# Spreading B by transfers, scan decays in PSUM, and five pipeline stages instead of three, in a four-layer block over 32 sequences

## The chip, the cores and the metric

The kernel runs on one core of one Trainium2 chip. The metric is the time of one execution on the device in microseconds (us), lower is better. A core has TensorE (PE in the profile; its weight loads are PEld), VectorE (DVE), ScalarE (ACT), GpSimd (POOL) and SyncE (SP, which here only issues transfers). Each engine works through its own instructions in program order and waits at semaphores for the others.

## The reference, cut to what matters

The input is 32 sequences of 256 tokens with 128 channels. Each passes four sublayers, and after each of them a residual is added and a layer norm is taken.

```python
# 1 "mixer": selective scan, d = 128 channels, n = 16 states
xs, z = split(x @ W_in);  xs, z = silu(dw_conv(xs)), silu(dw_conv(z))
dt_low, B, C = split(xs @ W_xdbl, [64, 80])
delta = softplus(dt_low @ W_dt + 2 * inv_dt)
h[d,n] = exp(-(n+1) * delta[d]) * h[d,n] + delta[d] * xs[d] * B[n]    # for each token
y[d] = sum_n h[d,n] * C[n] + D * xs[d];  out = concat(y, z) @ W_out + b_out
# 2 mixture of 8 experts: routing weights, silu(x Wg) * (x Wu), Wd, weighted sum
# 3 linear attention with a decay gamma
# 4 retrieval: 4 heads, two lists of 128 keys, top 8 of each, top 8 of the 64 pairs,
#   silu(x . down) * softmax(score) times up, plus a gated MLP
```

## The kernel before, in words

All 32 sequences go through a software pipeline. A sequence b passes three **stages**: `mixer` (sublayer 1), `middle` (2 and 3) and `picks` (4). Time is cut into rounds of `ROUND = 48` slots (line 42). In a round, each stage works on a different sequence; `LEAD` (line 43) says how many slots ahead of picks a stage runs: middle 65, mixer 128. `weave` (line 155) writes the program of an engine: for each slot it calls each stage of that engine with the sequence that is due, and the stage issues what its table has at that slot (`SCAN`, `TURN`, `EXPERT_IN`, `HOT` and so on, lines 49 to 97). A slot has no length; the tables only fix the order in which the instructions of different sequences stand on one engine. Buffers are kept apart by semaphore waits written by hand.

The **mixer** on a sequence: PE turns x to columns (line 804), convolves it as 16 matmuls (809), projects it (816 to 819) and makes dt (823). ACT applies silu (646) and softplus, the latter after a table load (663). DVE makes `delta` (1038) and `du = delta * xs` (1041). Then the inputs of the scan are made token by token: PE turns `du` (827), ACT copies it to `du_t`, and `scan_input` (625) multiplies it on ACT by the B of each token, as 32 ACTIVATEs of 128x128 per sequence (634); PE turns these back into channels (`turn_input`, 794) in the banks `b_ps` and `c_ps`. ACT makes 16 decays `dA = exp(-(n+1) delta)` in a block (678). A scan on DVE (1049) covers two states: it reads `dA` in SBUF and the turned input in PSUM and writes `state`, a ring of four. C is spread over all partitions by a transfer through DRAM (`spread_c`, 514, 2 MB). POOL multiplies each state pair by C (561) and adds the eight products up (567), adds the two halves to `y_sum` (572), and PE closes with ten matmuls (`MIX_OUT`, 842 to 848). The norm runs over DVE (statistics, 1026 to 1031), POOL (577 to 582) and ACT (622).

The **middle** stage turns x1 to columns, makes the routing weights by a long chain of small DVE operations (1064 to 1121), and for each of 8 experts: two pairs of matmuls (871), silu on ACT (705), product on DVE (1129), turning on PE (876), copy to `e_h` on ACT (710), and matmuls into the bank `mid_acc` (888). The attention follows, in `mid[0]`, `mid[1]` and `mid_acc`.

The **picks** stage turns x3, makes similarities (959), and searches on DVE: top 8 (1166), their places (1177), pairs (1186), names of experts (`name_experts`), layout (`lay_out`). Then it makes the dot products with all 2048 experts (969, silu on ACT 745), the MLP, one-hot patterns `hot_hi`, `hot_lo` (1299) and weighted ones `pick` (1314, 1317), spreads them by matmul (925 to 929), multiplies them with the dot products (`coefficients`, 1329) and sums up (939).

Of the kernel before, what the change touches and what calls it, by code (L numbers as in the profile page):

```python
# [87 lines left out]
MLP_IN = (7, 13, 16, 18)
MLP_MUL = (11, 14, 15, 17)
HOT = (14, 23)  # L90
PICKED = (15, 26)
SPREAD = (20, 20, 23, 23, 31, 32, 32, 32)
COEF = (21, 21, 23, 26, 29, 29, 30, 34)
SUM_START = (27, 34)
SUM_EXPERTS = (29, 29, 29, 31, 35, 35, 38, 38)
PICKS_VAR = 39
PICKS_NORM = 43

E_RING = 4
RING = 4  # L100
# [84 lines left out]
def build(nc, d, out):  # L185
    NB = d["x"].shape[0]
    with ExitStack() as ctx:
# [64 lines left out]
        delta = sb("delta", [T])  # L252
        du = sb("du", [T])
        dA = sb("dA", [STATES, T])
        b_tok = sb("b_tok", [H, STATES])
        du_t = sb("du_t", [H, P])
        dBu_t = sb("dBu_t", [2, 2, H, P])
        state = sb("state", [RING, 2 * T])
        state_c = sb("state_c", [2, 2 * T])
# [1195 lines left out]
```

## Time and profile before

| | |
|---|---|
| median of 3 runs | 2219.83 us (2219.22 to 2221.12) |
| the profiled execution: time, span | 2221.2 us, 2219.1 us |
| PE busy | 1931.5 us, 87% |
| DVE busy | 1803.9 us, 81% |
| ACT busy | 1399.1 us, 63% |
| POOL busy | 795.5 us, 36% |

The span is what the trace covers. The busy time of an engine is averaged over the filling of the pipeline, 28 alike rounds of about 65 us, and its emptying; so it is read again over a stretch of whole rounds. PE's idle time is the smallest, DVE's the next.

### The profile page before, as it was taken

To read this page: it belongs to the slowest core of one execution; us is meant where nothing else is said; L and a number is where in the kernel's file an instruction comes from. 1 tells how busy PE (TensorE), PEld (TensorE's weight loads), DVE (VectorE), ACT (ScalarE), POOL (GpSimd) and SP (SyncE) were. 2 spreads that over 40 slices of the span, in tenths; PEclk is the share of its full clock that TensorE was granted. 3 is DMA by queue.
4 is the path that set the end of the run, shared out by engine and by line. 5 is a ranking of instruction groups with operands and counts; after the bars stand their busy time and mean duration, and the time that the engine had idled before them with its cause. 6 is when DMAs were issued, how large, how long until landed. Compare 5 with 4: busy or idle time off the path is not lost.

```text
span 2219.1 us, 43190 instructions
## 1 busy us (share of the span) xinstructions
PE 1931.5 (87%) x14768; PEld 1614.7 (73%) x14768; DVE 1803.9 (81%) x5975; ACT 1399.1 (63%) x3622; POOL 795.5 (36%) x1036
## 2 busy tenths in 40 slices
PE   4568899988889998888999888899988889998886
PEld 2457777777777777777787777778777777777664
DVE  4338888888888888888888888888888888888876
ACT  4556666666666666666666666667666666766332
POOL 3332444332344433234443323444432344442200
PEclk7679999999999999999999999999999999999998
DMA  6111100111110011111001111101111110111000
GB/s 189 41 41 42 44 20 30 42 44 42 44 44 15 35 42 44 42 44 44 11 37 44 44 42 44 44 6 41 44 44 42 44 44 6 41 44 42 1 3 5
DMA packets 33366, 86.87 MB, mean 39 GB/s; under 512 B 4150, under 2 KB 27772, under 8 KB 28796
## 3 DMA queue, kind: packets, MB, share of 16 engines
q1 hardware_dynamic: 32352, 83.91, 10.2%
q8 instruction: 117, 1.92, 0.4%
q14 instruction: 101, 0.83, 0.1%
q10 hardware_dynamic: 796, 0.22, 0.0%
HBM read 79.40 MB, written 4.72 MB: 38 GB/s over the span
## 4 chain that ended last, share of the span: by engine, by line
PE 43%; POOL 15%; ACT 14%; issue 13%; DVE 13%; POOLq 0%; DVEq 0%; ACTq 0%
PE pick_sum L786 12%; POOL y_pair L567 10%; PE pick L786 8%; PE mid L786 7%; PE c_ps L786 7%; PE b_ps L786 4%; DVE hot_lo L1299 3%; POOL state_c L561 2%; PE b_ps L791 2%; DVE dots L1329 2%; PE mid_acc L786 2%; ACT L663 2%; DVE hot_hi L1299 2%; ACT L749 2%; ACT L752 2%
## 5 line engine op out<-in xcount | busy, mean ns | idle before, releaser
L561 POOL TENSOR_TENSOR state_c<-state,c_all 128x512 f32<-128x512 f32 x224 | 285.1, 1273 | 143.0 <-DVE state L1049 143.0
L634 ACT ACTIVATE dBu_t<-du_t,b_tok 128x128 f32<-128x128 f32 x1024 | 318.2, 391 | 1.7 <-DVE hi_names L1402 1.4
L589 POOL TENSOR_TENSOR minus_mean_middle<-zero,mean_var_middle 128x2 f32<-128x2 f32 x64 | 12.5, 195 | 804.2 <-DVE mean_var_middle L1031 804.2
L567 POOL TENSOR_TENSOR y_pair<-y_pair,state_c 128x512 f32<-128x512 f32 x224 | 284.8, 1271 | 17.6
L786 PE MATMUL mid<-moe_gu,x_t 128*128 128x256 f32 x1024 | 254.2, 387 | 5.1 <-ACT e_h L616 3.8
L786 PE MATMUL pick_sum<-w_up,dots 128*128 128x128 f32 x2048 | 252.0, 276 | 2.4 <-DVE dots L1329 2.4
L786 PE MATMUL pick<-x_t,w_down 128*128 128x256 f32 x1024 | 245.7, 388 | 0.0
L786 PEld LDWEIGHTS pick_sum<-w_up,dots 128*128 128x128 f32 x2048 | 238.7, 192 | 2.9 <-DVE dots L1329 2.9
L786 PEld LDWEIGHTS mid<-moe_gu,x_t 128*128 128x128 f32 x1024 | 189.0, 192 | 48.4 <-ACT e_h L616 22.1
L786 PEld LDWEIGHTS pick<-x_t,w_down 128*128 128x128 f32 x1024 | 178.8, 189 | 60.9 <-ACT sim L616 21.0
L1329 DVE TENSOR_TENSOR dots<-pick,dots 128x512 f32<-128x512 f32 x256 | 169.8, 682 | 64.4 <-PE pick L786 63.8
L745 ACT ACTIVATE dots<-pick 128x512 f32<-128x512 f32 x256 | 153.0, 598 | 97.8 <-PE pick L786 97.8
L1049 DVE TENSOR_TENSOR_SCAN state<-dA,b_ps 128x512 f32<-128x512 f32 x128 | 155.7, 1217 | 71.9 <-issue 53.8
L1129 DVE SCALAR_TENSOR_TENSOR e_w<-e_silu,w_tok,mid 128x128 f32<-128x128 f32 x512 | 149.0, 338 | 51.3 <-ACT e_silu L705 50.3
L786 PE MATMUL pick<-pick,hot_lo 128*128 128x64 f16 x4096 | 158.1, 197 | 30.8 <-DVE pick L1317 16.8
L786 PEld LDWEIGHTS pick<-pick,hot_lo 128*128 128x128 f16 x4096 | 143.4, 101 | 56.8 <-DVE pick L1317 26.1
L678 ACT ACTIVATE dA<-delta 128x255 f32<-128x255 f32 x512 | 163.5, 419 | 1.1 <-DVE delta L1038 1.1
L786 PE MATMUL mid_acc<-moe_d,e_h 128*128 128x128 f32 x1024 | 154.0, 278 | 10.5 <-ACT e_h L616 10.5
L1049 DVE TENSOR_TENSOR_SCAN state<-dA,c_ps 128x512 f32<-128x512 f32 x128 | 155.7, 1217 | 7.4 <-issue 7.3
L705 ACT ACTIVATE e_silu<-mid 128x256 f32<-128x256 f32 x256 | 94.5, 382 | 96.0 <-PE mid L786 95.7
L786 PEld LDWEIGHTS mid_acc<-moe_d,e_h 128*128 128x128 f32 x1024 | 136.8, 191 | 19.8 <-ACT e_h L616 16.6
L1299 DVE TENSOR_TENSOR hot_lo<-lo_names,lo 128x4096 f16<-128x4096 f16 x64 | 146.3, 2285 | 0.0
(214 smaller groups left out, 4237.0 us busy)
## 6 DMA issues: line engine op xcount, KB each, us to landing
c_all<-c_dram SPq DMA_DIRECT2D x32, 2048.0 KB, 7.4
x_in<-in_x SPq DMA_DIRECT2D x32, 128.0 KB, 2.1
out<-x SPq DMA_DIRECT2D x32, 128.0 KB, 1.8
w_down<-in_down_t SPq DMA_DIRECT2D x1, 1024.0 KB, 7.2
hot_lo<-in_expert_lo SPq DMA_DIRECT2D x1, 1024.0 KB, 7.6
moe_gu<-in_moe_Wg SPq DMA_DIRECT2D x1, 512.0 KB, 4.5
moe_gu<-in_moe_Wu SPq DMA_DIRECT2D x1, 512.0 KB, 5.9
moe_d<-in_moe_Wd SPq DMA_DIRECT2D x1, 512.0 KB, 7.0
```

The source lines that it names most:

```text
L561: pool.tensor_tensor(product, state[:, c % RING], c_all[:, 2 * c:2 * c + 2].rearrange("p n t -> p (n t)"), ALU.mult)\
L567: pool.tensor_tensor(y_pair[:], y_pair[:], product, ALU.add).then_inc(pair_added.sem, 1)
L634: last = act.activation(dBu_t[:, c % 2, n, h], du_t[:, h], ACT.Copy, scale=b_tok[:, h, 2 * c + n:2 * c + n + 1])
L663: act.preload_act_table_set("natural_log_exp_and_others")
L678: act.activation(dA[:, n, 1:T], delta[:, 1:T], ACT.Exp, scale=-float(n + 1))\
L705: act.activation(e_silu[:, e % 2], mid_tiles[e % 2][:, :, 0], ACT.Silu).then_inc(e_silu_ready.sem, 1)
L745: act.activation(dots[:, 2 * c:2 * c + 2], pick_ps[c % 2][:].rearrange("p (a t) -> p a t", a=2), ACT.Silu).then_inc(dots_ready.sem, 1)
L786: return pe.matmul(dst, lhs, rhs, start=start, stop=stop)
L1049: vec.tensor_tensor_scan(state[:, c % RING], dA[:, 2 * c:2 * c + 2].rearrange("p n t -> p (n t)"), scan_ps[c % 2][:], 0.0, ALU.mult, ALU.a ...
L1129: last = vec.scalar_tensor_tensor(e_w[:, e % 2, h], e_silu[:, e % 2, h], w_tok[:, h, e:e + 1], mid_tiles[e % 2][:, h, 1], ALU.mult, ALU.mult)
L1299: vec.tensor_tensor(hot[:].rearrange("p g (n e) -> p g n e", e=2), names[:].rearrange("p (n e) -> p n e", e=2).unsqueeze(1).broadcast_to(m ...
L1329: vec.tensor_tensor(part, cells, part, ALU.mult).then_inc(coef_ready.sem, 1)
```

## The change

1. **B is spread by transfers.** `save_bc` stores both B and C of a sequence (32 rows) to DRAM, and `spread_bc` brings each back to all partitions in two halves of 1 MB: `b_all` and `c_all`. The turning of `du`, the 32 ACTIVATEs and the 32 turns back on PE per sequence are gone, and so is the small projection that made B per token.
2. **POOL multiplies.** Eight new operations (`B_MUL`) multiply `b_all` by `du` in place, two states each.
3. **Decays in PSUM.** ACT writes the 16 decays, two at a time, into two banks `dA_0` and `dA_1`; a pair waits until the scan before the last has read its bank. The scan reads decays from PSUM and the input from `b_all`, and writes the state over its input. POOL's product with C is written over `c_all`.
4. **Five stages.** `front` (to `delta` and `du`) is split from mixer, and `search` (similarities to the layout of the names) from picks. The leads are now 0, 54, 111, 175 and 215 slots. `x_t`, `xs`, `z`, `delta`, `du`, `x3_t`, `hi_2`, `lo_2`, `p_2` have two copies.
5. **Banks.** `mid_acc` is gone: the experts' sum, the turned x1 and the scores live in `mid[0]` and `mid[1]`, and `e_h` keeps all eight experts, since the sum begins when the last but one has been copied. `b_ps` serves front and `MIX_OUT`.
6. **The order.** All tables and the order of the stages within a slot are new. `MIX_OUT` has its matmul on `y_sum` last.

```diff
-LEAD = dict(picks=0, middle=65, mixer=128)
+LEAD = dict(picks=0, search=54, middle=111, mixer=175, front=215)
...
-SCAN = (18, 19, 23, 28, 30, 34, 35, 37)
-TURN = (16, 19, 22, 26, 28, 33, 35, 36)
...
+B_MUL = (2, 3, 8, 13, 17, 17, 20, 30)
+DECAYS = (6, 10, 12, 16, 17, 26, 29, 30)
+SCAN = (12, 13, 14, 22, 24, 27, 32, 40)
+STATE_C = (25, 26, 34, 34, 34, 40, 40, 44)
...
+            def spread_bc(b, half):
+
+                few = STATES // 2
+                if half == 0:
+                    sp.wait_ge(bc_saved.sem, bc_saved.at(b))
+                if b > 0:
+                    sp.wait_ge(c_used.sem, c_used.at(b - 1, few // 2 * (half + 1)))
+                for start, at, loaded in ((0, b_all, b_loaded[half]), (STATES, c_all, c_loaded[half])):
+                    if start and b > 0:
+                        sp.wait_ge(pair_added.sem, pair_added.at(b - 1, few // 2 * (half + 1) - 1))
+                    sp.dma_start(at[:, half * few:(half + 1) * few],
+                                 bc_dram[b, start + half * few:start + (half + 1) * few].partition_broadcast(P))\
+                        .then_inc(loaded.sem, 16)
...
+                for c in due(B_MUL, slot):
+                    if c == 0:
+                        pool.wait_ge(du_ready.sem, du_ready.at(b))
+                    if c % 4 == 0:
+                        pool.wait_ge(b_loaded[c // 4].sem, b_loaded[c // 4].at(b))
+                    chunk = b_all[:, 2 * c:2 * c + 2]
+                    pool.tensor_tensor(chunk, chunk, du[:, b % 2].unsqueeze(1).broadcast_to([P, 2, T]), ALU.mult)\
+                        .then_inc(b_ready.sem, 1)
...
+                for c in due(DECAYS, slot):
+                    if c == 0:
+                        act.wait_ge(delta_ready.sem, delta_ready.at(b))
+                    if b > 0 or c > 0:
+
+                        act.wait_ge(scanned.sem, scanned.at(b, c - 1))
+                    for n in range(2):
+                        act.activation(dA_ps[c % 2][:, n * T + 1:(n + 1) * T], delta[:, b % 2, 1:T], ACT.Exp,
+                                       scale=-float(2 * c + n + 1)).then_inc(dA_ready.sem, 1)
...
-                    vec.wait_ge(c_used.sem, c_used.at(b, max(c - RING + 1, 0)))
-                    vec.tensor_tensor_scan(state[:, c % RING], dA[:, 2 * c:2 * c + 2].rearrange("p n t -> p (n t)"),
-                                           scan_ps[c % 2][:], 0.0, ALU.mult, ALU.add).then_inc(scanned.sem, 1)
+                    chunk = b_all[:, 2 * c:2 * c + 2].rearrange("p n t -> p (n t)")
+                    vec.tensor_tensor_scan(chunk, dA_ps[c % 2][:], chunk, 0.0, ALU.mult, ALU.add).then_inc(scanned.sem, 1)
```

How the order stands now, at the three places that matter. **DVE**, one-hot patterns of the first half of picks. Before (`hot`, `pick` and `p` belong to picks, `m_h` to its MLP, `dots` to the coefficients):

```order
L1351 TENSOR_TENSOR m_h<-m_silu,pick 128x256 [waits m_silu_ready]
L1299 TENSOR_TENSOR hot_hi<-hi_names,hi 128x2048 [waits spread_done,vector_picks_steps]
L1299 TENSOR_TENSOR hot_lo<-lo_names,lo 128x4096
L1351 TENSOR_TENSOR m_h<-m_silu,pick 128x256 [waits m_silu_ready]
L1314 TENSOR_TENSOR pick<-hot_hi,p 128x32x64 [waits vector_picks_steps]
L1317 TENSOR_TENSOR pick<-hot_hi,p 128x32x64
```

and after (`b_all<-dA,b_all` is a scan; `pair`, `key` and `score` belong to search, now of the next sequence):

```order
L1050 SCALAR_TENSOR_TENSOR b_all<-dA,b_all 128x512 [waits b_ready,dA_ready]
L1299 TENSOR_TENSOR hot_hi<-hi_names,hi 128x2048 [waits spread_done,named]
L1299 TENSOR_TENSOR hot_lo<-lo_names,lo 128x4096
L1129 SCALAR_TENSOR_TENSOR e_w<-e_silu,w_tok,mid 128x128 [waits e_turned,e_silu_ready]
L1129 SCALAR_TENSOR_TENSOR e_w<-e_silu,w_tok,mid 128x128
L1129 SCALAR_TENSOR_TENSOR e_w<-e_silu,w_tok,mid 128x128 [waits e_turned,e_silu_ready]
L1129 SCALAR_TENSOR_TENSOR e_w<-e_silu,w_tok,mid 128x128
L1356 TENSOR_TENSOR m_h<-m_silu,pick 128x256 [waits m_silu_ready] x2
L1186 TENSOR_TENSOR pair<-top 128x256 x2
L1050 SCALAR_TENSOR_TENSOR b_all<-dA,b_all 128x512 [waits b_ready,dA_ready]
L1192 CAST key<-top_i 128x128 [waits vector_search_steps]
```

The patterns have moved between the last two scans of a sequence. **POOL**, the same region: before, the last products of a sequence are followed by the norms and nothing else:

```order
L561 TENSOR_TENSOR state_c<-state,c_all 128x512 [waits pair_added,scanned]
L567 TENSOR_TENSOR y_pair<-y_pair,state_c 128x512 [waits pair_added,c_used]
L572 TENSOR_TENSOR y_sum<-y_pair 128x256 [waits mix_done,pair_added]
L577 TENSOR_TENSOR minus_mean_mixer<-zero,mean_var_mixer 128x2 [waits mix_var]
L578 TENSOR_TENSOR var_eps_mixer<-mean_var_mixer,eps_ln 128x2
```

After, from the multiplication of the last but one pair on:

```order
L565 TENSOR_TENSOR b_all<-b_all,du 128x512
L573 TENSOR_TENSOR c_all<-b_all,c_all 128x512 [waits c_loaded_0,scanned]
L573 TENSOR_TENSOR c_all<-b_all,c_all 128x512 [waits scanned,c_used]
L579 TENSOR_TENSOR y_pair<-c_all 128x512 [waits y_summed,c_used]
L565 TENSOR_TENSOR b_all<-b_all,du 128x512
L573 TENSOR_TENSOR c_all<-b_all,c_all 128x512 [waits scanned]
L582 TENSOR_TENSOR y_pair<-y_pair,c_all 128x512 [waits pair_added,c_used]
L573 TENSOR_TENSOR c_all<-b_all,c_all 128x512 [waits scanned]
```

The first product with C stands behind the seventh multiplication by `du`, so 17 operations of 128x512 follow each other to the end of the sequence. **ACT**, around the decays of the sixth to eighth pair. Before, all 16 decays stood in two rows without a table load of their own:

```order
L678 ACTIVATE dA<-delta 128x255 [waits scanned,delta_ready]
L678 ACTIVATE dA<-delta 128x255 x2
L616 ACTIVATE du_t<-b_ps 128x256 [waits du_turned]
L678 ACTIVATE dA<-delta 128x255 x13
L634 ACTIVATE dBu_t<-du_t,b_tok 128x128 [waits b_ready,b_tok_ready,du_t_ready]
```

After:

```order
L709 ACTIVATE e_silu<-mid 128x256 [waits e_w_ready,gu_done] x2
L684 ACT_TABLE_LOAD
L684 ACTIVATE dA<-delta 128x255 [waits scanned]
L684 ACTIVATE dA<-delta 128x255
L634 ACTIVATE e_h<-mid 128x256 [waits expert_out,e_turned]
L684 ACTIVATE dA<-delta 128x255 [waits scanned]
L684 ACTIVATE dA<-delta 128x255
L757 ACT_TABLE_LOAD [waits peer_done]
L757 ACTIVATE dots<-pick 128x512 [waits dots_done] x2
L634 ACTIVATE e_h<-mid 128x256 [waits expert_out,e_turned]
L634 ACTIVATE x_dbl<-b_ps 96x256 [waits bc_saved,proj_done]
L709 ACTIVATE e_silu<-mid 128x256 [waits e_w_ready,gu_done]
```

The decays now stand in pairs between silus, each with its table load; a whole round holds 10 table loads where it held 4.

## Rows read from the trace of the kernel before

**Rows 1.** The page, busy time of each engine over the span.
```profile
PE 1931.5 (87%) x14768; PEld 1614.7 (73%) x14768; DVE 1803.9 (81%) x5975; ACT 1399.1 (63%) x3622; POOL 795.5 (36%) x1036
```
**Rows 2.** Windows: stretch, length, then PE, PEld, DVE, ACT, POOL busy, clock, DMA.
```profile
0.00:191.00 191.00, 115.36 (x511) 88.97 (x512) 81.20 (x253) 96.82 (x260) 67.72 (x83) 0.75 0.25 79
1000.00:1649.00 649.00, 590.07 (x4607) 497.00 (x4606) 558.19 (x1861) 434.13 (x1129) 248.54 (x320) 0.98 0.10 38
2008.00:2219.00 211.00, 166.98 (x1352) 137.61 (x1350) 157.75 (x513) 85.26 (x198) 32.23 (x56) 0.90 0.04 13
2160.00:2219.00 59.00, 38.14 (x290) 29.31 (x288) 36.33 (x125) 13.42 (x24) 2.46 (x8) 0.84 0.02 5
```
**Rows 3.** Chain that ended last: start, us; convolutions of two sequences 28 rounds apart.
```profile
191.01 4.82 PE c_ps L786 x16
...
2008.43 4.07 PE c_ps L786 x16
```
**Rows 4.** Groups by line: what the change takes away (busy, mean ns | idle before).
```profile
L634 ACT ACTIVATE dBu_t<-du_t,b_tok 128x128 f32<-128x128 f32 x1024 | 318.2, 391 | 1.7 <-DVE hi_names L1402 1.4
...
L791 PE MATMUL b_ps<-ident,dBu_t 128*128 128x128 f32 x512 | 81.1, 283 | 15.4 <-ACT dBu_t L634 14.9 <-DVE state L1049 0.3
L791 PE MATMUL c_ps<-ident,dBu_t 128*128 128x128 f32 x512 | 79.8, 280 | 1.4 <-ACT key_map L616 1.2
...
L786 PE MATMUL c_ps<-w_dbl,xs 128*128 128x16 f32 x128 | 19.8, 268 | 4.7 <-ACT z L646 2.8
...
L791 PE MATMUL b_ps<-ident,du 128*128 128x128 f32 x64 | 13.2, 290 | 9.2 <-DVE du L1041 9.2
```
**Rows 5.** Groups by line: POOL's product, and one of the four table loads.
```profile
L561 POOL TENSOR_TENSOR state_c<-state,c_all 128x512 f32<-128x512 f32 x224 | 285.1, 1273 | 143.0 <-DVE state L1049 143.0
...
L663 ACT ACT_TABLE_LOAD x32 | 41.1, 1283 | 0.6
```
**Rows 6.** Transfers: the spreading of C, KB, median us from issue to landing.
```profile
c_all<-c_dram SPq DMA_DIRECT2D x32, 2048.0 KB, 7.4
```
**Rows 7.** Timelines of ACT and DVE, a middle round: operations that chain (a) repeats.
```profile
1084.19 0.60 ACT L745 ACTIVATE dots<-pick 128x512 f32<-128x512 f32 x1 [0.71 <-PE pick L786]
...
1092.99 0.38 ACT L705 ACTIVATE e_silu<-mid 128x256 f32<-128x256 f32 x1 [0.48 <-PE mid L786]
...
1087.64 0.07 DVE L1177 MATCH_VALUE_LOAD top_i<-top,sim 128x8 f32 x1
...
1089.46 0.74 DVE L1186 TENSOR_TENSOR pair<-top 128x256 f32<-128x256 f32 x2
...
1094.06 0.58 DVE L1129 SCALAR_TENSOR_TENSOR e_w<-e_silu,w_tok,mid 128x128 f32<-128x128 f32 x2
```
**Rows 8.** One line, off_center on DVE: ns min/median/max of 32.
```profile
L1070 DVE TENSOR_SCALAR off_center<-inh x32: 174/534/546, 94.0 to 2098.8; 128x16 f32<-128x16 f32 x32
```
**Rows 9.** Timeline, a middle round: that operation beside POOL's product.
```profile
1060.75 1.29 POOL L561 TENSOR_TENSOR y_pair<-state,c_all 128x512 f32<-128x512 f32 x1 [2.60 <-DVE state L1049]
...
1061.53 0.54 DVE L1070 TENSOR_SCALAR off_center<-inh 128x16 f32<-128x16 f32 x1
```
**Rows 10.** Timeline, the filling: a scan with two SBUF operands beside POOL.
```profile
44.75 1.53 POOL L567 TENSOR_TENSOR y_pair<-y_pair,state_c 128x512 f32<-128x512 f32 x1
...
43.58 1.64 DVE L1393 TENSOR_TENSOR_SCAN decay<-m_h,diagonal 128x256 f32<-128x256 f32 x1
45.26 1.10 DVE L1395 COPY decay<-decay 128x128 f32<-128x128 f32 x1
```
**Rows 11.** Timeline of DVE and of POOL in a middle round: where each works alone.
```profile
1035.59 1.22 DVE L1299 TENSOR_TENSOR hot_hi<-hi_names,hi 128x2048 f16<-128x2048 f16 x1
...
1056.76 0.20 POOL L589 TENSOR_TENSOR minus_mean_middle<-zero,mean_var_middle 128x2 f32<-128x2 f32 x1 [21.91 <-DVE mean_var_middle L1031]
```
**Rows 12.** Timeline of DVE, a middle round: first and last operation of a search.
```profile
1081.39 3.17 DVE L1166 MAX8 top<-sim 128x8 f32<-128x128 f32 x16
...
1100.77 0.24 DVE L1279 STREAM_TRANSPOSE slot_pt<-slot_p 128x64 f32<-128x64 f32 x1
```

More of the change, by code:

```diff
@@ L88 @@
[L88 to L100, printed above, removed]
+LEAD = dict(picks=0, search=54, middle=111, mixer=175, front=215)
+FIRST_ROUND = (max(LEAD.values()) + ROUND - 1) // ROUND
+PE_ORDER = ("picks", "search", "middle", "mixer", "front")
+ACT_ORDER = ("search", "picks", "middle", "mixer", "front")
@@ new lines @@
+DVE_ORDER = ("picks", "search", "front", "middle", "mixer")
+X_TURN = 0
+CONV = 18
+PROJ = 23
+DT = 33
+DELTA = 40
+B_MUL = (2, 3, 8, 13, 17, 17, 20, 30)
+DECAYS = (6, 10, 12, 16, 17, 26, 29, 30)
+SCAN = (12, 13, 14, 22, 24, 27, 32, 40)
+STATE_C = (25, 26, 34, 34, 34, 40, 40, 44)
+MIX_OUT = 44
+MIX_VAR = 44
+MIX_NORM = 46
+LOGITS = 1
+DISTANCES = 1
+FALLOFF = 6
+WEIGHTS = 2
+EXPERT_IN = (2, 6, 14, 14, 15, 21, 24, 26)
+EXPERT_ACT = (4, 7, 13, 13, 17, 22, 24, 26)
+EXPERT_MUL = (7, 7, 12, 13, 15, 20, 20, 26)
@@ L109 @@
 VEC_MIDDLE = 26
-VEC_PICKS = 81
+VEC_SEARCH = 71
+VEC_PICKS = 9
 def due(places, slot):
@@ L251, in build @@
         dt_pos = sb("dt_pos", [T])
[L252 to L259, printed above, removed]
+        delta = sb("delta", [2, T])
+        du = sb("du", [2, T])
         y_pair = sb("y_pair", [2 * T])
@@ L605, in picks @@
                     pool.tensor_tensor(shift[:], minus_mean[:], rstd[:], ALU.mult).then_inc(pick_rstd.sem, 1)
-            steps = {stage: dict(mixer=mixer, middle=middle, picks=picks)[stage] for stage in DVE_ORDER}
+            steps = {stage: dict(front=front, mixer=mixer, middle=middle, search=search, picks=picks)[stage] for stage in DVE_ORDER}
             weave(steps, -FIRST_ROUND, NB)
@@ L645, in mixer @@
                     for half, dst in ((0, xs), (1, z)):
-                        act.activation(dst[:], c_ps[:, half * T:(half + 1) * T], ACT.Silu,
+                        act.activation(dst[:, b % 2], b_ps[:, half * T:(half + 1) * T], ACT.Silu,
                                        bias=conv_b[:, half:half + 1]).then_inc(xz_ready.sem, 1)
@@ L771, in _ @@
             act.wait_ge(consts_vec.sem, consts_vec.at(0))
-            steps = {stage: dict(mixer=mixer, middle=middle, picks=picks)[stage] for stage in ACT_ORDER}
+            steps = {stage: dict(front=front, mixer=mixer, middle=middle, search=search, picks=picks)[stage] for stage in ACT_ORDER}
             weave(steps, -FIRST_ROUND, NB)
@@ L999, in _ @@
             pe.wait_ge(consts_pool.sem, consts_pool.at(0))
-            steps = {stage: dict(mixer=mixer, middle=middle, picks=picks)[stage] for stage in PE_ORDER}
+            steps = {stage: dict(front=front, mixer=mixer, middle=middle, search=search, picks=picks)[stage] for stage in PE_ORDER}
             weave(steps, -FIRST_ROUND, NB)
@@ L1348, in picks @@
                     yield from lay_out(b)
+                    own.end()
+            def picks(b, slot):
+                own = vec_c
+                own.at(b)
+                for n in due(COEF, slot):
+                    coefficients(b, n)
+                    yield
                 for j in due(MLP_MUL, slot):
```

395 lines of the change are left out of this document (180 added, 215 removed).

## The prediction

> **What bounds the kernel now.** I read the page first [rows 1]: PE is busy 87% of the span and DVE 81%. Both figures hold the filling and emptying of the pipeline, so the second view is the windows [rows 2]. In ten whole rounds of 64.9 us PE is busy 59.0 us a round, DVE 55.8, ACT 43.4 and POOL 24.9, and TensorE's clock is granted at 0.98. PE has 5.9 us of idle time in a round, DVE 9.1. PE bounds the middle of the run, with DVE 3.2 us behind. The third view, the chain that ended last, gives the pace: the same convolution of two sequences 28 apart starts at 191.01 and at 2008.43 [rows 3], which is 64.9 us a round and 1817 us for 28 rounds. The other 402 us are the filling (191) and the emptying (211), with DVE busy 81 and 158 us [rows 2]. So the time is 28 rounds R + 402, and the questions are what the new R is and what becomes of the 402.
>
> **Taken from PE.** The turns back into b_ps and c_ps, the turn of du and the small projection are 81.1 + 79.8 + 13.2 + 19.8 = 193.9 us [rows 4], over 32 sequences 6.1 us a round. PE falls to 52.9 us.
>
> **Taken from and given to ACT.** The products are 318.2 us [rows 4], 9.9 us a round, and with the copies of du_t and b_tok some 10.5. The order has 10 table loads in a round for 4, each 1.283 us [rows 5]: plus 7.7. ACT stays near 40.6 us. That is no bound by load; what the loads do to the chain of the experts is below. The decays are the same 16 operations with another target. Writing PSUM instead of SBUF might take 0.05 us more or less of each, 0.8 us a round on an engine with some 20 us free: nothing.
>
> **Given to POOL.** Eight operations of 128x512 at 1.273 us [rows 5] are 10.2 us a round: 24.9 + 10.2 = 35.1. POOL is far from a bound, too.
>
> **Transfers.** B doubles 2 MB per sequence that land in 7.4 us [rows 6]. The first halves may start when four products of the sequence before are done, some 15 slots (20 us) ahead of the first multiplication, and the second halves when the eighth is, 20 slots before they are read. Cost nothing; the cover is gone only if POOL's last product slips by over 10 us. The store of a finished sequence stands between the two halves on SP; it waits for a sequence five back, which is done by then.
>
> **DVE keeps all its work.** Its operations are the same ones: scans of one PSUM and one SBUF operand as before, search, patterns, coefficients. So DVE is the next bound, at 55.8 us and some 0.7 us of gaps between small dependent steps that no stage fills: 56.5.
>
> **Waits that DVE will still have.** I followed one round through the new order with the durations of the trace. Most chains close ahead of DVE, because search is now a sequence ahead of the patterns and front a sequence ahead of the scans. Two don't. (a) The product of the fifth expert: between the product of the third and the silu of the fifth ACT has e_h, a pair of decays, a table load, two dots of 0.60, e_h, x_dbl and the silu of 0.38 [rows 5, 7], 5.1 us and some 1.5 us of hand-overs and matmuls. Meanwhile DVE has sixteen searches, 0.26 us each by the seven between 1087.64 and 1089.46, and the fourth expert's product of 0.58 [rows 7], 4.8 us in all: it waits 1.8 us. (b) The last products of the MLP and the first two coefficients stand behind ACT's softplus group with its load: 0.8 us. Together 2.6; bounds 1 and 6, since a chain over four engines that are 60 to 90% busy is never followed exactly. R would be 59.1 on this alone.
>
> **The lock between DVE and POOL.** This is the term that the order before hides. The operation off_center takes 174 ns where POOL is idle, but 534 ns in the median [rows 8], and its rows show why: it starts while POOL's product runs and ends 0.03 us after it [rows 9]. In the filling, a scan of only 256 columns with both operands in SBUF takes 1.64 us; the POOL operation issued during it takes 1.53 instead of 1.27; and the copy behind takes 1.10 and ends 0.08 us after that POOL operation does [rows 10]. So an operation of one engine can hold up the other for up to a whole operation, 1.27 us, and it hits DVE, the new bound. In the order before this happens to off_center alone, as the patterns run from 1035.59 on, in a stretch in which POOL was idle for 21.9 us up to 1056.76 [rows 11]. Afterwards POOL works 35 us of a round and the patterns stand between the last two scans, where POOL has a row of 17 operations to do. I count 12 exposed operations: hot_hi and hot_lo, two pair, key, score_d and two pick there, and the four of the second half beside the first three multiplications by du. Each pays between nothing and 1.27 us. I take half an operation (0.64, a random moment of a busy POOL) for seven of them, as POOL is idle for some and DVE may go on without a break in others: 4.5 us. Bounds 1 and 10. The Trainium skill ("SBUF — State Buffer", "Who interferes with whom") says that a DVE instruction with two SBUF inputs, or in a 2-port mode, and a GpSimd instruction that reads SBUF lock each other out wholly, the first issued going first; by that rule all twelve are exposed, and the trace agrees with its 534 for 174 ns [rows 8]. It also says that a scan with one PSUM operand is free of it.
>
> **R** is 56.5 + 2.6 + 4.5 = 63.6 us, 1.3 less than 64.9.
>
> **Filling and emptying.** The pipeline is longer, 263 slots from the first turn to the store for 176, but the rounds at its ends are short. Filling: front of the first sequence waits for the weights, to about 48 us (the set-up copies behind them run until 46.4 now [rows 10]); then 22 us (eight multiplications and the first products), two rounds of 37.5 paced by POOL (24 operations at 1.27 and the norm's round trip of 7) and one of 50 with search and middle: 195. Emptying: 57, 55, 45 and, for picks alone, 38, since the last round of 59 us [rows 2] had a search of 20 us in it [rows 12]: 195. Together 390 for 402, 12 less, bounds 30 either way.
>
> **Sum.** 28 x (63.6 - 64.9) = -36, and -12 for the ends: the span goes from 2219.1 to 2171. The profiled execution took 2.1 us more than its span and lies 1.4 above the median, so the median would be 2172.
>
> **The rivals.** (1) *The forecast*: DVE bounds and the lock gives back most of what PE gained; R 62 to 65, 2125 to 2208. Chance 0.45.
>
> (2) *The lock is cheap*: DVE keeps going through a block, and POOL is the one that waits; the lock costs 1 us, R = 60.1 and with -12 the span is 2219 - 134 - 12 = 2073. For it: DVE issues hot_lo right behind hot_hi, with no wait between, and POOL has 25 us to spare. Against: the copy and the scan of [rows 10], where DVE waited. Chance 0.27.
>
> (3) *Slower*: the table loads lie in the ring of the middle stage. x1's bank is now the attention's, so the next sequence starts only when the attention before has been read, and ACT pays exp, silu, exp, silu in the routing and first experts. Three of the six added loads on that ring are 3.9 us; R = 63.6 + 3.9 = 67.5, the span 2219 + 73 - 12 = 2280. It decides from 1.7 us on, when R passes 65.3 and the ends' 12 us are used up. For it: the ring took almost the whole round already, and it lost a bank. Against: ACT is idle for a third of a round, so that some loads fall into waits. Chance 0.20.
>
> (4) *No gain from a longer pipe*: R as in (1) at its upper end, and the ends 30 us longer: 2215 to 2225. Chance 0.08.
>
> **How the numbers follow.** The likeliest is (1), 2172. To leave out no more than 2 in 10 the range goes to (2) at 2070 and to most of (3), 2270. A measurement can tell 0.2%, 4 us, from no change. Faster: all of (2), most of (1), a little of (4): 0.74. Within 0.2%: 0.05. Slower: 0.21.
>
> **What would show it.** In the new profile a round of 63.6 us with DVE busy over 57 us (held-up operations count as busy); hot_hi above its 1.22 us [rows 11] in the mean and pair above its 0.74 for two [rows 7], the scans as long as before; PE about 53 us a round. If these durations are as before, (2) holds. If DVE's idle time before e_w, behind e_silu, is over 6 us a round, (3) does. The prediction is wrong if R is set by a transfer or if the scans themselves slow down with decays in PSUM.

## The result and the profile after

The changed kernel takes 2206.18 us (2203.18 to 2206.84, 4 runs) where the kernel before, beside it, takes 2220.47 (2219.22 to 2221.85). The ratio is 0.9933, with a 95% interval of 0.9916 to 0.9950: 14 us faster, where 48 were forecast. The profiled execution took 2203.18 us, its span 2200.9.

Of the page, the busy times that answer to [rows 1], and the transfers that answer to [rows 6] (KB each, median us from issue to landing):

```profile
PE 1843.9 (84%) x13552; PEld 1546.0 (70%) x13552; DVE 1889.7 (86%) x5976; ACT 1307.1 (59%) x2723; POOL 1304.7 (59%) x1292
...
b_all<-bc_dram SPq DMA_DIRECT2D x64, 1024.0 KB, 4.8
c_all<-bc_dram SPq DMA_DIRECT2D x64, 1024.0 KB, 7.1
```

The transfers stay hidden, as forecast: POOL waits for one only once, for 43.6 us ahead of its very first multiplication. The windows that answer to [rows 2] (length, then PE, PEld, DVE, ACT, POOL busy, clock, DMA):

```profile
0.00:224.00 224.00, 119.35 (x428) 86.05 (x429) 106.10 (x293) 100.62 (x204) 115.55 (x125) 0.70 0.34 116
345.00:1938.00 1593.00, 1404.52 (x10577) 1190.91 (x10576) 1462.32 (x4653) 1015.84 (x2125) 1035.20 (x1003) 0.96 0.21 72
2008.00:2201.00 193.00, 151.85 (x1278) 128.97 (x1278) 140.48 (x453) 64.60 (x132) 32.91 (x50) 0.92 0.01 4
```

Over the span PE's busy time fell by 88 us, and that of DVE, which keeps the same operations, rose by 86. The chain that ended last gives the pace, as in [rows 3]; these two are 25 rounds apart:

```profile
345.06 3.46 PE b_ps L795 x16
...
1938.12 3.46 PE b_ps L795 x16
```

That is 63.72 us a round for 64.9. By the second window PE is busy 56.2 us of it, DVE 58.5, ACT 40.6, POOL 41.4. The span less 28 rounds is 417 us for the ends, where it was 402. So the rounds gave 33 us and the ends took 15 back.

Where DVE's and POOL's time comes from, in the groups by line (busy, mean ns | idle before):

```profile
L1050 DVE TENSOR_TENSOR_SCAN b_all<-dA,b_all 128x512 f32<-128x512 f32 x256 | 309.2, 1210 | 8.4 <-ACT dA L684 4.8 <-POOL b_all L565 3.4 <-issue 0.2
L1299 DVE TENSOR_TENSOR hot_lo<-lo_names,lo 128x4096 f16<-128x4096 f16 x64 | 207.3, 3239 | 0.0
L1314 DVE TENSOR_TENSOR pick<-hot_hi,p 128x2048 f16<-128x2048 f16 x64 | 107.8, 1685 | 0.0
L1317 DVE TENSOR_TENSOR pick<-hot_hi,p 128x2048 f16<-128x2048 f16 x64 | 107.7, 1684 | 0.0
L1299 DVE TENSOR_TENSOR hot_hi<-hi_names,hi 128x2048 f16<-128x2048 f16 x64 | 90.6, 1416 | 3.4 <-PE pick L795 3.4
...
L565 POOL TENSOR_TENSOR b_all<-b_all,du 128x512 f32<-128x512 f32 x256 | 431.2, 1705 | 57.2 <-DMA b_all<-bc_dram 43.6 <-DVE du L1038 13.6
```

In the same view of the kernel before, hot_lo took 2285 ns, the two picks 1218 and 1221, hot_hi 1218 and a scan 1217. The operations with two SBUF operands have grown, the scan has not, and POOL's products with C have grown from 1273 ns [rows 5] to 1488. Its new multiplications by du take 1705 in the mean, and 1.23 us each where nothing disturbs them (seven in 8.60 us, below). With pair (411 to 526 ns) the groups of DVE have grown by 140 us. Groups overlap a little on their engine (in the changed kernel DVE's add up to 2129 us where it is busy 1890), so their growth isn't the growth of its busy time, which is 86 us. The timeline of a middle round (start, us, engine, line) shows how it comes about, first POOL, then DVE, then PE behind them:

```profile
1080.88 7.70 POOL L565 TENSOR_TENSOR b_all<-b_all,du 128x512 f32<-128x512 f32 x3 [0.48 <-DVE du L1038]
...
1081.88 3.35 DVE L1299 TENSOR_TENSOR hot_lo<-lo_names,lo 128x4096 f16<-128x4096 f16 x1
1085.16 2.29 DVE L1314 TENSOR_TENSOR pick<-hot_hi,p 128x2048 f16<-128x2048 f16 x1
1087.37 2.28 DVE L1317 TENSOR_TENSOR pick<-hot_hi,p 128x2048 f16<-128x2048 f16 x1
1089.58 0.55 DVE L1138 TENSOR_TENSOR probs<-mid,decay 128x384 f32<-128x384 f32 x1
...
1090.18 1.66 PE L795 MATMUL mid<-v,probs 128*128 128x129 f32 x6 [3.83 <-DVE probs L1138]
...
1092.50 3.48 PE L795 MATMUL pick_sum<-w_up,dots 128*128 128x128 f32 x16
```

The two engines take turns: each of the three DVE operations is longer by 1.07 us, about one POOL operation, and three POOL operations take 7.70 us for 3.8. Behind them stands probs, for which PE waits 3.83 us. Then comes a second price. In the windows of this stretch (same columns) the granted clock is at its lower level of 1.2 GHz from the last microsecond of that wait on:

```profile
1085.00:1089.00 4.00, 1.31 (x8) 0.85 (x6) 4.00 (x3) 3.00 (x7) 3.57 (x2) 0.97 0.11 33
1089.00:1093.00 4.00, 2.82 (x24) 2.76 (x25) 3.34 (x9) 0.00 (x0) 0.00 (x0) 0.50 0.02 4
1093.00:1097.00 4.00, 4.00 (x38) 3.99 (x37) 2.86 (x7) 1.47 (x4) 2.97 (x6) 0.68 0.00 0
```

In windows of 1 us it is 1.00 from 1087, 0.87 from 1088, 0.50 from 1089 to 1095, 0.72 from 1095 and 1.00 again from 1096; PE waits from 1086.35 to 1090.18.

### The profile page after: what moved, and what is told of

Read it like the earlier page. It is cut to its first block, busy times and chain, and to the rows that moved or that the text cites. A ratio compares the mean times of both kernels' runs of the same rounds, so it can differ in the third digit from the quotient of the medians.

```text
span 2200.9 us, 39851 instructions
## 1 busy us (share of the span) xinstructions
PE 1843.9 (84%) x13552; PEld 1546.0 (70%) x13552; DVE 1889.7 (86%) x5976; ACT 1307.1 (59%) x2723; POOL 1304.7 (59%) x1292
## 4 chain that ended last, share of the span: by engine, by line
PE 61%; DVE 19%; issue 7%; ACT 7%; POOL 4%; DMA 0%; DVEq 0%; ACTq 0%; POOLq 0%
PE pick L795 21%; PE mid L795 18%; PE pick_sum L795 13%; PE b_ps L795 8%; DVE hot_lo L1299 5%; DVE pick L1317 3%; PE mid L800 2%; DVE hot_hi L1299 2%; DVE pick L1314 2%; ACT L684 2%; ACT dA L684 1%; DVE dots L1329 1%; POOL c_all L573 1%; POOL y_pair L582 1%; DVE stats_middle L1021 1%
## 5 line engine op out<-in xcount | busy, mean ns | idle before, releaser
L565 POOL TENSOR_TENSOR b_all<-b_all,du 128x512 f32<-128x512 f32 x256 | 431.2, 1705 | 57.2 <-DMA b_all<-bc_dram 43.6
L573 POOL TENSOR_TENSOR c_all<-b_all,c_all 128x512 f32<-128x512 f32 x256 | 380.9, 1488 | 94.2 <-DVE b_all L1050 91.7
L1050 DVE TENSOR_TENSOR_SCAN b_all<-dA,b_all 128x512 f32<-128x512 f32 x256 | 309.2, 1210 | 8.4 <-ACT dA L684 4.8
L795 PE MATMUL pick_sum<-w_up,dots 128*128 128x128 f32 x2048 | 292.7, 303 | 0.0
L582 POOL TENSOR_TENSOR y_pair<-y_pair,c_all 128x512 f32<-128x512 f32 x192 | 273.0, 1422 | 15.0
L795 PEld LDWEIGHTS pick_sum<-w_up,dots 128*128 128x128 f32 x2048 | 276.2, 215 | 1.5
L1299 DVE TENSOR_TENSOR hot_lo<-lo_names,lo 128x4096 f16<-128x4096 f16 x64 | 207.3, 3239 | 0.0
L795 PE MATMUL pick<-key_map,x_t 128*128 128x512 f32 x256 | 126.4, 617 | 24.5 <-ACT x_t L634 24.5
L800 PE MATMUL mid<-ident,e_w 128*128 128x128 f32 x512 | 92.7, 283 | 57.4 <-DVE e_w L1129 57.2
L795 PE MATMUL mid<-v,probs 128*128 128x129 f32 x192 | 49.3, 423 | 107.6 <-DVE probs L1138 107.6
```

The lines of the kernel that those rows point to most:

```text
L565: pool.tensor_tensor(chunk, chunk, du[:, b % 2].unsqueeze(1).broadcast_to([P, 2, T]), ALU.mult)\
L573: pool.tensor_tensor(product, state, product, ALU.mult).then_inc(c_used.sem, 1)
L582: pool.tensor_tensor(y_pair[:], y_pair[:], product, ALU.add).then_inc(pair_added.sem, 1)
L795: return pe.matmul(dst, lhs, rhs, start=start, stop=stop)
L800: last = pe.transpose(dst[:, h * P:(h + 1) * P], x[:, h], ident[:])
L1050: vec.tensor_tensor_scan(chunk, dA_ps[c % 2][:], chunk, 0.0, ALU.mult, ALU.add).then_inc(scanned.sem, 1)
```

## The experiments

Each was timed beside the kernel before. The round is the distance of POOL's y_sum over 23 to 27 steady rounds. The last column is the start of y_sum of sequence 4 and dates the end of the filling. short_pool, short_b_mul, expert_copy and short_experts_01 leave work out, the others don't.

| Kernel | us | ratio to before, 95% | round | y_sum 4 |
|---|---|---|---|---|
| changed | 2206.2 | 0.9933 [0.9916, 0.9950] | 63.57 | 311.8 |
| short_pool | 2025.1 | 0.9124 [0.9100, 0.9148] | 58.27 | 277.9 |
| short_b_mul | 2046.9 | 0.9217 [0.9201, 0.9232] | 58.27 | 299.4 |
| pool_waits | 2068.2 | 0.9309 [0.9289, 0.9328] | 58.58 | 311.9 |
| pool_waits_second | 2060.8 | 0.9278 [0.9263, 0.9294] | 58.42 | 309.3 |
| decays_sbuf | 2349.4 | 1.0586 [1.0569, 1.0604] | 67.88 | 335.8 |
| expert_copy | 2201.1 | 0.9911 [0.9894, 0.9927] | 63.70 | 307.7 |
| after_3_copies | 2349.7 | 1.0582 [1.0565, 1.0600] | 68.26 | 326.2 |
| waits_3_copies | 2188.8 | 0.9859 [0.9842, 0.9875] | 62.60 | 322.2 |
| after_pe_work | 2281.2 | 1.0272 [1.0255, 1.0289] | 65.85 | 314.6 |
| waits_pe_work | 2178.7 | 0.9815 [0.9798, 0.9831] | 62.30 | 309.5 |
| waits_warm_fill | 2077.3 | 0.9346 [0.9331, 0.9362] | 58.55 | 322.8 |
| short_experts_01 | 2202.4 | 0.9917 [0.9901, 0.9934] | 63.70 | 310.5 |
| after_fill_waits | 2195.5 | 0.9901 [0.9886, 0.9916] | 63.13 | 302.3 |
| both_waits | 2052.1 | 0.9237 [0.9224, 0.9251] | 58.42 | 301.0 |

**Is the lock the price? short_pool, short_b_mul.** The edit to POOL's multiplications in short; short_pool shortens its products and additions for y in the same way:

```diff
-chunk = b_all[:, 2 * c:2 * c + 2]
+chunk = b_all[:, 2 * c:2 * c + 2, 0:2]
```

> Left out: Pool's eight multiplications of B by du, its eight products with C and seven additions a round run on 2 or 4 columns in place of 512, so y is wrong; every wait and semaphore stays. Theory (VectorE sets the round, and the loss is the time that Pool holds VectorE's one-hot operations, 4.4 us a round by their growth from 2285 to 3239 ns and the like): those four lines fall back to about 2285, 1218, 1221 and 1218 ns, the round falls from 63.7 to about 59.3 us, and the kernel runs in 2206 - 28 x 4.4 = 2083 us, less what the fill gives. Rival 1 (the ring of the middle stage, about 60 us long in the fill, sets the round): the four lines fall back, but the round stays at 60 to 63.7 us, 2110 to 2206. Rival 2 (the fill is paced by Pool, as I had forecast): sequences 0 to 3 of the mixer stand 37 us or less apart, and the fill gives 60 us more. Theory for the fill: they stand 48, 60, 60 apart as now, since the middle stage's own chain paces them.

> Left out: only Pool's multiplications of B by du run on 2 columns in place of 512 (y is wrong); the products and additions for y stay whole. It tells how much of the lock comes with the work that the change gave to Pool. Theory: those 256 x 1.7 us are 431 of Pool's 1085 us and meet VectorE in proportion, so 1.8 to 2.5 us of the 4.4 us a round go, 2206 - 28 x 2.2 = 2145 us; hot_lo at about 2600 to 2900 ns. Rival (the B multiplications are what gates the scans and so the round): more than with all of the lock gone, 2090 or below. Rival (middle ring): 2170 to 2206.

With all of POOL's large operations short, hot_lo is back at 2285 ns and the round gives 5.3 us, a little more than the theory's 4.4. The middle ring doesn't hold it at 60. But short_b_mul gives the same round, though its hot_lo is still 2770 ns and its hot_hi 1407, 1.35 us a round of held time. So what is held beside the products of the first half costs nothing, and what the multiplications by du hold seems to cost more than its own length (in these two runs POOL's work is short as well; the next two leave it whole). Its expectation was missed: it gave all, not half.

**The same with no work left out: pool_waits, pool_waits_second.** POOL stands aside in one place (the first piece, before the multiplications by du) or in two (the second piece, before a product with C, only in pool_waits):

```diff
 pool.wait_ge(du_ready.sem, du_ready.at(b))
+if b >= 4:
+    pool.wait_ge(picks_ready.sem, picks_ready.at(b - 4))
...
+if c == 5 and b >= 3:
+    pool.wait_ge(vec_c.sem, (b - 3) * VEC_PICKS + 2)
```

> Pool is made to stand aside: before its first multiplication of B by du it waits for the second half's products for the tables, and before its sixth product with C for the first half's hot_lo; nothing is left out, and Pool's work stays whole. Theory (the time that Pool holds VectorE is on the path): the four one-hot lines fall to about 2285, 1218, 1220, 1220 ns; Pool loses about 1.3 and 2 us a round in waits, which its 22 idle us of a round take; the round falls from 63.6 to 58.3 to 59.2 us, and the kernel to 2206 - 28 x 4.4 to 5.3 = 2058 to 2083 us. Rival (B multiplied later makes the scans late, or the two runs with short Pool work were faster because less work was there, not because nothing was held): the lines fall, the round stays at 62 to 64 us, 2170 to 2210.

> Only the second of Pool's two waits: before the first multiplication of B by du, for the second half's products for the tables. Here the three multiplications of B that the change added stood beside hot_lo and both picks (3.35, 2.29 and 2.28 us); the first half's hot_hi and hot_lo (1.71 and 3.35) stand beside products with C, and stay held. Of the 5.0 us a round that both waits gave, theory: in proportion to the growth of the lines, 3.2 of 4.7 us, so 3.4 us a round and 2206 - 95 = 2110 us. Rival (the second half alone is on the path; the run with short B multiplications alone had the full gain though 1.35 us stayed held): 2068 to 2080.

One wait, before POOL's first multiplication by du, is worth 145 us. The second wait adds nothing (2068.2 with it, 2060.8 without). The 2110 us expected of one wait were missed: it gives more than its share of the held time. The groups of pool_waits_second:

```profile
L1301 DVE TENSOR_TENSOR hot_lo<-lo_names,lo 128x4096 f16<-128x4096 f16 x64 | 177.4, 2772 | 0.0
...
L1316 DVE TENSOR_TENSOR pick<-hot_hi,p 128x2048 f16<-128x2048 f16 x64 | 78.0, 1219 | 0.0
```

This wait takes (3239 - 2772) x 2 = 0.93 us a round off hot_lo, as much off each pick and 0.38 off hot_hi (1416 to 1227 ns), 3.2 us together. On the other side pair grows from 526 to 798 ns, 0.5 us a round, since POOL's work now falls beside it. The round fell by 5.15. Counted on PE, that is 3.1 us less idle time and 2.0 us less busy time for the same matmuls (56.1 to 54.1 us over ten rounds from 1000 us on). PE's waits in the changed kernel from 400 to 1700 us (us, times, longest):

```profile
PE mid L795 <- DVE probs L1138: 76.7, 20, 3.8
```

and its groups there:

```profile
L795 PE MATMUL pick_sum<-w_up,dots 128*128 128x128 f32 x1312 | 188.7, 304 | 0.0
...
L795 PE MATMUL mid<-v,probs 128*128 128x129 f32 x120 | 33.0, 447 | 76.7 <-DVE probs L1138 76.7
```

The same waits and the same groups of pool_waits_second:

```profile
PE mid L797 <- DVE probs L1140: 13.1, 22, 0.6
```

```profile
L797 PE MATMUL pick_sum<-w_up,dots 128*128 128x128 f32 x1408 | 176.9, 279 | 0.0
...
L797 PE MATMUL mid<-v,probs 128*128 128x129 f32 x132 | 20.6, 292 | 13.1 <-DVE probs L1140 13.1
```

64 matmuls a round at 25 ns less and 6 at 155 less are 2.5 us in records that overlap a little, and the granted clock of 400 to 1700 us went from 0.96 to 1.00. That the lower clock is the second part of the price is read from these rows; no run held the clock down by itself.

**Is it the operands? decays_sbuf.** One part of the change undone:

```diff
-dA_ps = [bank("dA_0"), bank("dA_1")]
+dA_ps = [sb("dA_0", [2 * T]), sb("dA_1", [2 * T])]
```

> One part of the change undone: the two buffers of decays lie in SBUF in place of PSUM, all else as in the changed kernel. The scan then reads both of its operands from SBUF, which it does in neither kernel. Theory A (what holds VectorE beside Pool is two operands in SBUF): the scans, 1210 ns now and 1217 before, grow too where Pool runs, by up to 1 us each for perhaps half of the 256, so the round grows by 2 to 6 us and the kernel is at 2260 to 2370 us; ScalarE's decays go from 378 back to about 419 ns, 0.65 us a round that ScalarE has free. Theory B (only the 16 bit operations are held): scans stay at 1.2 us, the time stays within 0.3% of 2206.

```profile
L1050 DVE TENSOR_TENSOR_SCAN b_all<-dA,b_all 128x512 f32<-128x512 f32 x256 | 403.1, 1578 | 8.8 <-POOL b_all L565 5.6 <-ACT dA L684 3.0 <-issue 0.2
...
L1186 DVE TENSOR_TENSOR pair<-top 128x256 f32<-128x256 f32 x64 | 71.8, 1160 | 0.0
```

The same scan takes 1210 ns with one operand in PSUM and 1578 with both in SBUF, and the kernel 143 us more. The scans' group grew by 94 us; pair (526 to 1160 ns) and key (247 to 956) grew too. Without the decays in PSUM the changed kernel would be 6% slower than the kernel before. The Trainium skill ("SBUF — State Buffer", "Who interferes with whom") has this as a rule, that a DVE instruction with two SBUF inputs contends with a GpSimd instruction that reads SBUF; the two runs agree with it.

**Table loads: expert_copy.** The experts' Silu becomes a plain copy, so the loads around it go.

```diff
-act.activation(e_silu[:, e % 2], mid_tiles[e % 2][:, :, 0], ACT.Silu)
+act.activation(e_silu[:, e % 2], mid_tiles[e % 2][:, :, 0], ACT.Copy)
```

> Left out: the Silu of the eight experts is a plain copy in place of the function (the output is wrong), so ScalarE needs no table load between an expert and a decay; all else stays. Theory: ScalarE has 23 us of 64 free in a round, so the steady round moves by less than 1 us (63.2 to 63.7), but the fill, whose chain has loads of 1.3 us on it, gets shorter by about 3 to 6 us for each of four rounds: 2206 - 12 to 24 - 14 = 2170 to 2194 us. Rival (the table loads lie on the middle ring, and this sets the round): 4 to 8 loads of 1.28 us a round are gone, the round falls by 3 us or more, 2120 or below.

ACT's busy time fell by 174 us and the round not at all; y_sum of sequence 4 came 4 us earlier, where 12 to 24 were expected of the filling. My rival (3) is out. Its sign is absent too, in the changed kernel from 345 to 1938 us:

```profile
L1129 DVE SCALAR_TENSOR_TENSOR e_w<-e_silu,w_tok,mid 128x128 f32<-128x128 f32 x400 | 114.9, 338 | 26.7 <-ACT e_silu L709 26.7
```

That is 1.1 us a round before e_w, not over 6.

**What sets the round: three copies, PE work.** The copy of e_h is made three times in a row, or 16 matmuls of zeros are added ahead of the tables' sum, each in the changed kernel and in a kernel without the lock:

```diff
+for k in range(2):
+    copy(e_h[:, e], mid[e % 2][:, 0:T]).then_inc(again.sem, 1)
+    act.wait_ge(again.sem, again.at(b, 2 * e + k + 1))
 copy(e_h[:, e], mid[e % 2][:, 0:T]).then_inc(e_h_ready.sem, 1)
...
+for k in range(2):
+    mm(pick_sum[:, h * P:(h + 1) * P], zeros[:], zeros[:], start=False, stop=False)
```

> The changed kernel, with each expert's copy out of PSUM (e_h, 383 ns) made three times in a row, each waiting for the last: 16 more copies, about 7 us a round put into the chain of the middle stage, on ScalarE, which has 23 us of 64 free. Theory: the fill rounds in which the middle stage has started are paced by its chain, so y_sum of sequences 1 to 2, 2 to 3 stand 69 to 70 us apart in place of 62.6 and 63.8; the steady round, set by VectorE with the time that Pool holds it, rises by 0 to 3 us: 2206 + 14 to 20 + 0 to 84 = 2220 to 2310. Rival (the middle's chain sets the steady round too): all rounds are 7 us longer, 2400. Rival (fill paced by other work): fill as it is.

> The kernel in which Pool stands aside, with the same three copies. Both runs with short Pool work had a round of 58.27 us, though one of them still had VectorE held for 1.35 us a round; something else sets 58.3. If it is the chain of the middle stage (58.0 us between y_sum 1 and 2 of the fill in the run with all Pool work short), the round becomes 65, 2270 us or more. If it is TensorE (53.9 us busy of 58.3 at full clock) or VectorE (53.5), it rises by 0 to 3 us: 2060 to 2150.

> The changed kernel with work put back on TensorE: 16 matmuls of zeros, 128 x 128 of 128 (0.275 us each, 4.4 us a round, three quarters of the 6 us that the change took from it), added to pick_sum ahead of the tables' sum. It asks whether what TensorE was relieved of was worth anything with VectorE held. Theory (VectorE with the held time is the bound): the round rises by 0 to 1.5 us, 2206 to 2250. Rival (the queues are so coupled that work on any engine counts, as 7 us of ScalarE's copies cost 4.7): up by 3 to 4.4 us, 2290 to 2330.

> The kernel in which Pool stands aside, with the same 16 matmuls: 54.2 + 4.4 = 58.6 us of TensorE in a round of 58.6. Theory: now TensorE is the bound, or nearly, and the round rises by 3 to 4.4 us, 2068 + 84 to 123 = 2150 to 2190. Rival (the middle's chain through all three engines sets 58.6, TensorE not): 0 to 1.5 us, 2068 to 2110.

The copies add some 5.5 us to ACT's busy time of a round (40.6 to 46.2; it was idle 23), and cost 4.7 us with the lock and 4.0 without. The matmuls, 4.4 us by my estimate, add 3.8 us to PE's busy time without the lock (54.2 to 58.0) and 2.9 with it (56.1 to 59.0); they cost 3.7 and 2.3. For the copies and for the matmuls with the lock, the runs fell between theory and rival; only waits_pe_work came as its theory had it, with PE nearly the bound once the lock is gone. "DVE is the bound" is too simple. The in-order queues share one round, so in these four runs work in a chain between engines counted for more than half wherever it was, while work beside the chains (table loads) counted for nothing. If taking work from PE is worth what adding it costs, PE's relief was worth 0.6 to 0.8 of its length under the lock and nearly all of it without.

**The filling: waits_warm_fill, short_experts_01, after_fill_waits, both_waits.** The rounds of the filling, y_sum to y_sum, are 48.2, 62.6, 63.8 and 62.4 us; I had 37.5, 37.5, 50. In short_pool they are 41.9, 58.0, 61.9 and 58.1, so POOL's own pace doesn't set them. after_3_copies, with the middle's chain some 7 us longer, has 50.8, 63.5, 69.0 and 68.1: the second round didn't follow, the third and fourth did.

> The kernel in which Pool stands aside, with about 500 small matmuls of zeros (bf16, 256 columns) into a bank that is not yet used, put only into the fill where TensorE waits (ahead of y_sum, ahead of the experts' transposes of sequences 0 and 1, ahead of the convolution steps of sequences 1 and 2), so that the granted clock doesn't fall to 0.57 to 0.63 there. Theory (the fill was missed because TensorE's pieces on the chain run at half the clock: 25 us of the first middle stage's 66, 7.01 us for 33 matmuls that take 4.59 at the higher clock): the clock of 74 to 150 us rises above 0.8, the fill gets 10 to 25 us shorter, 2043 to 2058 us. Rival (dependences, not the clock; the added matmuls stand in the way): 2066 to 2085.

```diff
+if b <= 2:
+    warm(60 if b == 0 else 30)
 pe.wait_ge(y_summed.sem, y_summed.at(b))
```

The edit shows one of the places where zeros are multiplied. The clock of 48 to 74 us rose from 0.63 to 0.90 and that of 112 to 150 from 0.72 to 0.90 against pool_waits, and the kernel lost 9 us: not the clock, or not more than the added matmuls cost.

```diff
+few = 8 if b <= 1 else P
...
-act.activation(e_silu[:, e % 2], mid_tiles[e % 2][:, :, 0], ACT.Silu)
+act.activation(e_silu[:, e % 2, :, 0:few], mid_tiles[e % 2][:, :, 0, 0:few], ACT.Silu)
```

> The changed kernel, where for sequences 0 and 1 alone the experts are cut to 8 of their columns (gate and up matmuls, Silu, product and copy; so the output of these two is wrong); every step, wait and slot stays, and Pool's work too. It asks whether the middle stage's chain paces the fill. Of that chain it takes about 7 us of gate and up matmuls (14.5 us for 32 of them on the granted clock of 0.63), 3 us of products and 2 to 3 us of Silu and copies in each of the two rounds, 12 to 13 us. Theory: y_sum of sequences 1, 2, 3 and 4, which stand 62.6, 63.8, 62.4 apart, move to about 52, 52 and 62, so sequence 4's y_sum is 20 to 25 us earlier than 311.8, and the kernel at 2206 - 20 to 25 = 2181 to 2186 us. Rival (the fill is paced by Pool or by the mixer's own chain, 48.2 us and more): less than 5 us, 2201 or above.

It came 4.9 and 6.8 us earlier at sequences 1 and 2 and was only 1.3 earlier at 4. The theory's 20 to 25 us fell: a shorter chain of experts alone doesn't shorten the filling. What I found then, in DVE's timeline of the changed kernel in the filling, beside POOL's seven multiplications:

```profile
85.93 1.02 DVE L1064 TENSOR_SCALAR r_exp<-r_exp 128x16 f32<-128x16 f32 x1
...
87.28 0.90 DVE L1070 TENSOR_SCALAR off_center<-inh 128x16 f32<-128x16 f32 x1
88.21 1.19 DVE L1074 SCALAR_TENSOR_TENSOR dist<-off_center 128x16 f32<-128x16 f32 x1
...
80.77 8.60 POOL L565 TENSOR_TENSOR b_all<-b_all,du 128x512 f32<-128x512 f32 x7
```

Three waits, in the filling alone, take them apart:

```diff
+if (b, c) in ((1, 3), (2, 6), (3, 6)):
+    pool.wait_ge(weights_ready.sem, weights_ready.at(b - 1))
```

> The changed kernel, in which Pool waits in three places of the fill alone (sequence 1 before its fourth multiplication of B, sequences 2 and 3 before their seventh) until the middle stage's expert weights of the sequence before are ready; the steady rounds are untouched. In the fill VectorE's small operations on SBUF (r_exp, off_center, dist, zone_w, fb_w, rank, key_sum and others) take 0.8 to 1.3 us each beside Pool's multiplications where they take 0.15 to 0.4 us with Pool idle: about 8 us at 86 to 97, 7 at 152 to 162 and 9 at 208 to 220 us, all on the chain. Theory: these 24 us are what the fill has over my forecast (224 for 195); Pool has idle time behind them (9.3 and 7.3 us waiting for scans), so y_sum of sequences 2 to 4 comes 7, 14 and 20 us earlier than 185.6, 249.4 and 311.8, and the kernel takes 2206 - 15 to 24 = 2182 to 2191 us. Rival (Pool's work put off makes the scans and products late by as much): within 5 us of 2206.

> The same three waits, with the one wait for the second half's patterns (the kernel at 2060.8 us). Nothing is left out. Theory: 2037 to 2046 us. Rival: 2056 to 2066.

```profile
85.85 0.17 DVE L1066 TENSOR_SCALAR r_exp<-r_exp 128x16 f32<-128x16 f32 x1
...
86.35 0.17 DVE L1072 TENSOR_SCALAR off_center<-inh 128x16 f32<-128x16 f32 x1
86.56 0.17 DVE L1076 SCALAR_TENSOR_TENSOR dist<-off_center 128x16 f32<-128x16 f32 x1
```

The operations are free again, in these rows of after_fill_waits, and y_sum of sequences 2, 3 and 4 comes 7.4, 10.4 and 9.5 us earlier (this profiled execution, 2181.8 us, lies 14 us under the median of its five, so it flatters the run). The median fell by 11 us (the ratio by 0.0032, with intervals that just meet), and by 9 between pool_waits_second and both_waits. The theory had 15 to 24: some 10 of the miss are the lock again, the rest is not. both_waits leaves nothing out and is the fastest such version: 7.6% under the kernel before.

## Why the prediction was right and wrong

- **The direction and the round were right in the sum, the round partly by luck.** R was to be 63.6 and is 63.7. Its terms were DVE's work 55.8, waits and gaps 3.3, the lock 4.5. Measured, they are 53.4 (DVE busy in short_pool, where the lock is all but gone), 5.2 and 5.0 (58.4 over ten rounds from 1000 us on, less 53.4); the misses make up for each other. DVE's waits are small ones for ACT and PE, before top, e_w, dots, den and m_h, none of which adds up to over 1.2 us a round. PE was to be near 53 us and is 56.2; without the lock, at the full clock, it is 54.1. So the 6.1 us of matmul records that the change took away were 4.9 us of PE's busy time: records overlap, and those of the kernel before add up to 2303 us where PE is busy 1931.5.
- **The lock term was right in size, its parts were not.** 4.5 us were forecast; the groups grew by 140 us, 4.4 a round. Of it the first half's is free, and the second half's 3.2 us cost 5.15: PE idles behind it and, as the rows have it, then runs at 1.2 GHz for some matmuls. I had no term for that. Each of the three patterns that stand wholly beside POOL pays nearly one whole POOL operation, 1.07 us, not the half that I took.
- **The failed step is "Filling and emptying".** The ends were to be 390 us, 12 less than before, and are 417, 15 more. The emptying was to be 195 us and is 193. The filling was to be 195 and is 224: I let POOL pace its rounds at 37.5, 37.5 and 50. short_pool shows that POOL doesn't. The filling ends in my sum where picks begins with sequence 0, in the timeline of PE:

```profile
231.35 1.89 PE L795 MATMUL pick<-x_t,w_down 128*128 128x256 f32 x8
...
2008.74 1.46 PE L795 MATMUL pick<-x_t,w_down 128*128 128x256 f32 x6
```

By this mark the filling is even 231 us, with 63.5 a round behind it; 224 is what is left at 63.72. (The rounds from y_sum to y_sum, 175 us for 125, can't be set against the 29 us one by one, since y_sum stands 13 slots behind my cut.) The rounds in which the middle stage runs take about 60 us though no engine is full:

```profile
112.00:150.00 38.00, 25.63 (x108) 19.79 (x109) 12.54 (x32) 17.02 (x39) 16.08 (x23) 0.63 0.32 115
```

That stage fills 47 of 48 slots with what is mostly one serial chain; in the changed kernel it goes from x1 to x3 of sequence 0 between 81 and 148 us. The lock on small operations is 10 us of the excess. The cause of the remaining 19 stays open. I put them down to the length of that chain, but no run isolates it: short_experts_01 cut the chain and gained 1.3 us by sequence 4, after_3_copies lengthened it and sequence 4 came 14.4 later. PE is busy two thirds of that stretch at a clock of 0.63, and waits_warm_fill, which raised the clock, put its own matmuls in the way; so the clock isn't excluded either. With a forecast of 28 x 1.3 = 36 us for the rounds, an error of 27 in the ends takes most of the gain: -48 became -14.

- **Rival (2), the lock is cheap**, is refuted by the rows; its time, 2073, is near what the kernel takes once POOL stands aside (2060.8). **Rival (3), table loads**, is refuted by expert_copy. **Rival (4), longer ends,** had the right mechanism with too long an R. By its own terms (R 65, ends 30 us over the 390) it comes to 2240, not to 2215 to 2225. The scans did not slow down with decays in PSUM, and those fell from 419 to 378 ns each.
- **Where did the expected gain go?** PE was relieved of 4.9 us a round; 1.2 came out. What three POOL operations beside the second half's patterns cost is 5.15, and one wait on POOL brings it back: the round is then 58.4 us, 6.5 under that of the kernel before.

## What to carry to other kernels

When work moves to POOL, look at which DVE operations with two SBUF operands it will run beside, and let POOL wait for them: where both run large operations both lose, so taking turns on purpose costs a POOL that has idle time almost nothing and frees DVE and all that stands behind it. Don't price the filling of a pipeline by the load of one engine: here it was 29 us longer, and the serial chain of a stage is the first thing to follow instead, though the runs didn't prove that it sets the pace. And if two terms of a forecast are of opposite sign and of the size of the gain, the sum says little; give the ends as much care as the round.

## What the runs showed that was not expected

- With a wait of 3.83 us on TensorE comes a granted clock of 0.50 from 1089 to 1095 us, over 1 us before the wait ends to 5 us after; 16 matmul records that take 2.03 us in both_waits take 3.48. A delay on one engine so seems to cost more than its length on another. The 16 in both_waits:

```profile
1017.43 2.03 PE L799 MATMUL pick_sum<-w_up,dots 128*128 128x128 f32 x16
```

- Held time is not always paid: 1.35 us a round in the first half of short_b_mul changed nothing.
- Small operations suffer most: 128x16 operations of 0.17 us take 0.90 to 1.19 beside POOL's 1.23 us ones, while POOL's seven take 8.60 us, undisturbed. Two of these three, r_exp and off_center, have one SBUF operand only, so two operands aren't the whole condition; the reciprocal between them takes 0.25 us in either run. Between large ones of both engines the loss is shared (DVE's three 3.2 us longer, POOL's three 4.0).
